# A recommendation tower on one core: a new order of head, turns 0 and 1 and last turn, and a third queue for the last reads of z

**Trace summary.** One profiled execution on the slowest core, in us unless ns is written; L12 is line 12 of the kernel. 1 busy time (PEld: TensorE's weight loads), 2 busy tenths in 40 slices (PEclk: granted clock), 3 DMA queues, 4 the chain that ended last, 5 costly groups with the idle time before them and its releaser, 6 DMA issues.

```text
span 359.6 us, 14584 instructions
## 1 busy us (share of the span) xinstructions
PE 325.3 (90%) x6336; PEld 304.4 (85%) x6336; DVE 266.3 (74%) x783; ACT 176.4 (49%) x280; POOL 247.9 (69%) x264
## 2 busy tenths in 40 slices
PE   0866799987999999999999999999999999997696
PEld 0856688876999999998999999998999999997585
DVE  3999978995988669867888678876985789712331
ACT  2555546372425645465445653564447453464214
POOL 4777777777777777777777777777777777775000
PEclk9999999996999999999999999999999999998999
DMA  8999533465422833273334632283326532441230
GB/s 192 265 256 243 150 107 120 128 203 157 114 74 95 227 81 98 67 244 104 102 72 160 188 98 71 66 249 95 94 71 209 139 97 67 145 100 48 67 80 0
DMA packets 33741, 46.26 MB, mean 129 GB/s; under 512 B 20300, under 2 KB 23628, under 8 KB 33677
## 3 DMA queue, kind: packets, MB, share of 16 engines
q1 hardware_dynamic: 24420, 27.49, 26.6%
q0 software_dynamic: 8192, 16.79, 17.6%
q10 hardware_dynamic: 1065, 1.04, 0.9%
HBM read 38.21 MB, written 7.09 MB: 126 GB/s over the span
## 4 chain that ended last, share of the span: by engine, by line
PE 70%; DVE 17%; DMA 5%; issue 4%; SPq 2%; ACT 1%; DVEq 0%
PE select_ps L688 34%; DVE onehot L541 12%; PE gram_ps L717 12%; PE mlp_ps L732 8%; PE turn_ps L702 7%; PE mlp_ps L744 4%; PE mlp_ps L734 3%; DVE tab_lo L514 2%; DMA ids_sb<-in_ids_cols 2%; SPq L279 1%; DMA z_dram<-gram_sb 1%; DMA half_dram<-gram_sb 1%; DMA late<-z_dram 1%; PE gram_ps L832 1%; DVE gram_sb L553 1%
## 5 line engine op out<-in xcount | busy, mean ns | idle before, releaser
L366 POOL DMA_INDIRECT rows_sb<-in_tbl,idx x256 | 247.0, 965 | 81.3 <-issue 76.6
L541 DVE TENSOR_SCALAR onehot<-ids_sb,row_ids_f 125x256 fp32r<-125x256 int32 x640 | 199.8, 383 | 19.7 <-DMA ids_sb<-in_ids_cols 13.9
L688 PE MATMUL select_ps<-onehot,tab_hi 125*128 125x256 f32 x640 | 166.7, 297 | 20.7 <-DVE tab_lo L514 10.8
L688 PE MATMUL select_ps<-onehot,tab_lo 125*128 125x256 f32 x640 | 159.8, 286 | 0.0
L688 PEld LDWEIGHTS select_ps<-onehot,tab_hi 125*128 125x128 f32 x640 | 124.5, 194 | 26.5 <-issue 21.4
L688 PEld LDWEIGHTS select_ps<-onehot,tab_lo 125*128 125x128 f32 x640 | 124.8, 195 | 0.0
L404 ACT COPY xt<-turn_ps 128x512 f32<-128x512 f32 (+1 forms) x65 | 79.5, 1227 | 28.8 <-PE turn_ps L702 25.6
L393 ACT COPY xt<-select_ps 128x256 f32<-128x256 f32 x50 | 33.8, 695 | 55.5 <-PE select_ps L688 44.9
L717 PEld LDWEIGHTS gram_ps<-xt 128*27 128x27 f32 x4096 | 43.8, 105 | 19.5 <-issue 10.8
L717 PE MATMUL gram_ps<-xt 128*27 128x27 f32 x4096 | 52.6, 193 | 8.0 <-issue 4.2
L702 PE MATMUL turn_ps<-ident,rows_sb 128*128 128x128 f32 x256 | 40.7, 282 | 0.0
(11 more groups left out here) (81 smaller groups left out, 272.8 us busy)
## 6 DMA issues: line engine op xcount, KB each, us to landing
ids_sb<-in_ids_cols SPq DMA_DIRECT2D x21, 384.0 KB
z_dram<-gram_sb SPq DMA_DIRECT2D x7, 864.0 KB, 4.4
rows_sb<-in_tbl,idx POOLq DMA_INDIRECT x256, 2.5
xt<-in_tbl SPq DMA_DIRECT2D x7, 448.0 KB
late<-z_dram SPq DMA_DIRECT2D x84, 26.0 KB
ids_sb<-in_ids_cols SPq DMA_DIRECT2D x17, 128.0 KB, 7.7
x_sb<-in_dense_t SPq DMA_DIRECT2D x8, 128.0 KB
late<-in_w SPq DMA_DIRECT2D x4, 256.0 KB
```

The source lines that it names most:

```text
L366: gp.indirect_dma_start(out=rows_sb[:, h % 2, f, :], out_offset=None, in_=gathered_tables[f], in_offset=bass.IndirectOffsetOnAxis(ap=idx[: ...
L541: ins = dve.tensor_scalar(onehot[:, (c0 + c) % RING, :], ids_sb[0:VP, n % 2, k % IDS_PART, :], row_ids_f[:, int(k == NS - 1), r:r + 1], No ...
L688: mm = pe.matmul(select_ps[:, s % 2, 0:COLS], tab[:, VAT[k] + r, :], onehot[:, (c0 + c) % RING, :], start=(r == 0 and tab is tab_hi), stop ...
```

**Starting point.**

| | before |
|---|---|
| median of 3 runs | 360.15 us (358.29 to 362.73) |
| the profiled execution | 361.37 us, span 359.6 us |
| TensorE matmul busy | 325.3 us, 90% of the span |
| VectorE busy | 266.3 us, 74% |
| GpSimd busy | 247.9 us, 69% |
| ScalarE busy | 176.4 us, 49% |
| HBM traffic | 126 GB/s over the span |

**Computes.**

```python
e = jnp.stack([tbl_0[ids[:, 0]], ..., tbl_25[ids[:, 25]]], axis=1)        # [2048, 26, 128]
combined = jnp.concatenate([dense_features[:, None, :], e], axis=1)       # [2048, 27, 128]
interactions = jnp.einsum('bfd,bgd->bfg', combined, combined)
iu, ju = jnp.triu_indices(27, k=1)
z = jnp.concatenate([dense_features, interactions[:, iu, ju]], axis=1)    # 128 + 351 columns
h = jnp.concatenate([z, dense_features], axis=1)                          # 607 columns
h = jnp.maximum(h @ W_top1 + b_top1, 0.0)                                 # 512
h = jnp.maximum(h @ W_top2 + b_top2, 0.0)                                 # 256
y = h @ W_top3                                                            # [2048, 1]
```

**Change tried.** The list of row numbers for the gathers is loaded in two pieces, the first half's ahead of all else. The loads of the head are issued by SyncE in another order, with the first table's among them, which ScalarE issued before. The ids have three buffers of three tables instead of two, and are loaded in parts of 1, 3, 3 and 3 tables. Loads of 117 rows of weights are cut into 112 and 5. The splits of the first three weight blocks move from the middle of turn 1 to the end of turn 0 (ScalarE) and the start of turn 1 (VectorE). At the end of turns 0 and 1 TensorE turns rows and selects in another order, and VectorE copies a Gram matrix before it waits for z. In the last turn both pieces of a Gram block come ahead of the first layer's blocks 0 and 1, and block 2 moves behind the last turned rows, between the last half's Gram pieces. Of the 15 reads of the last half's z, SyncE, ScalarE and GpSimd issue every third each. In the last layer 2, the two products with `h1_hi` come ahead of the wait for `h1_lo`.

```diff
-    PARTS = [(k, min(k + IDS_PART, NS)) for k in range(0, NS, IDS_PART)]
+    PARTS = [(max(k - IDS_PART, 0), k) for k in range(1, NS + 1, IDS_PART)]
...
             def load_weight(s, n, src, free_at):
                 if free_at:
                     sp.wait_ge(lo_ready, free_at)
-                sp.dma_start(weight_stage(s, n), src).then_inc(weight_in[s], DMA)
+                whole = n // 16 * 16
+                sp.dma_start(weight_stage(s, whole), src[0:whole, :]).then_inc(weight_in[s], DMA)
+                if whole < n:
+                    sp.dma_start(weight_stage(s, n)[whole:n, :], src[whole:n, :]).then_inc(weight_in[s], DMA)
...
-            sp.dma_start(idx[:, :, :], idx_in_order).then_inc(idx_in, DMA)
-            load_one(0)
-            load_one(1)
-            for k in range(1, NS):
+            sp.dma_start(idx[:, 0:1, :], idx_in_order[:, 0:1, :]).then_inc(idx_in[0], DMA)
+            for k in range(NS):
+                load_one(k)
                 load_table(k)
-                if k + 1 < NS:
-                    load_one(k + 1)
+                if k == 2:
+                    sp.dma_start(idx[:, 1:HALVES, :], idx_in_order[:, 1:HALVES, :]).then_inc(idx_in[1], DMA)
                 if k == 7:
                     load_x(0)
...
-            load_ids(1, 0)
-            load_ids(1, 1)
+            for n in range(3):
+                load_ids(1, n)
...
-                load_ids(i, 2)
+                load_ids(i, 3)
...
+                if i < LAST:
+                    load_ids(i + 1, 0)
...
                 if i < LAST:
-                    load_ids(i + 1, 0)
                     load_ids(i + 1, 1)
                 read_z(i - 1)
                 if i < LAST:
+                    load_ids(i + 1, 2)
                     load_x(i + 1)
...
             write_half(0)
             read_half(0, runs)
-            read_half(1, runs[0::2])
+            read_half(1, runs[0::3])
...
-            gp.wait_ge(idx_in, DMA)
             for h in range(HALVES):
+                if h < 2:
+                    gp.wait_ge(idx_in[h], DMA)
...
+            gp.wait_ge(z_split, LAST * 2)
+            gp.wait_ge(half_out[1], DMA)
+            for e0, n, c, p0 in runs[2::3]:
+                gp.dma_start(z_sb[p0:p0 + n, c, P:2 * P].rearrange("p (j q) -> p j q", j=NJ),
+                             bass.AP(tensor=half_dram.tensor, offset=half_dram.offset + P * F * QUAD + e0 * QUAD,
+                                     ap=[[(F + 1) * QUAD, n], [QUAD * F * QUAD, NJ], [1, QUAD]])
+                             ).then_inc(half_rest[c], DMA)
...
+                for e0, n, c, p0 in runs[1::3]:
...
-                    if i == 1 and k in (1, 2, 3, 5, 6, 8):
-                        weight_hi((1, 2, 3, 5, 6, 8).index(k))
+                    if i == 0 and k >= NS - ZC:
+                        weight_hi(k - (NS - ZC))
+                    if i == 1 and k in (4, 5, 7):
+                        weight_hi((4, 5, 7).index(k) + ZC)
...
                 copy_turned(2 * i + 1, 1)
                 if i >= 2:
                     result(i - 2)
+                copy_turned(2 * i + 1, 2)
                 if i == LAST:
                     layer1(i - 1, 0)
-                copy_turned(2 * i + 1, 2)
-                if i == LAST:
                     layer1(i - 1, 1)
-                    layer1(i - 1, 2)
                     copy_turned(2 * i + 1, 3)
                     copy_turned(2 * i + 1, 4)
+                    layer1(i - 1, 2)
                     act.wait_ge(gram_copied, 4 * TURNS)
                     act.dma_start(half_dram[1], gram_half[:, 1, :, :]).then_inc(half_out[1], DMA)
                     layer1(i - 1, 3)
...
-            src = selected_tables[0].rearrange("(p c) d -> p (c d)", c=VC[0])
-            act.dma_start(stage(0)[0:112, :], src[0:112, :]).then_inc(stage_in[0], DMA)
-            act.dma_start(stage(0)[112:VP, :], src[112:VP, :]).then_inc(stage_in[0], DMA)
...
                     place_x(0)
                 else:
                     make_onehot(i, 2)
+                    if i == 1:
+                        for c in range(ZC):
+                            weight(c)
                     copy_gram(2 * i - 2, 1)
                     place_x(i)
                     for k in range(3, NS):
-                        if i == 1 and k >= 4:
-                            weight(k - 4)
+                        if i == 1 and k in (5, 6, 7, 9):
+                            weight((5, 6, 7, 9).index(k) + ZC)
                         make_onehot(i, k)
                         if i >= 2 and k in (3, 6, 8, 9):
                             split_h1(i - 2, (3, 6, 8, 9).index(k))
                             copy_gram(2 * i - 1, 0)
                         if k == 8:
                             copy_gram(2 * i - 1, 1)
-                    if i == 1:
-                        weight(6)
                     split_x(i - 1)
                 if i < LAST:
                     make_onehot(i + 1, 0)
                     make_onehot(i + 1, 1)
+                copy_gram(2 * i, 0)
                 if i:
                     split_z(i - 1)
-                copy_gram(2 * i, 0)
...
+            copy_gram(2 * LAST, 1)
+            split_x_last()
             split_h1(LAST - 1, 0)
-            copy_gram(2 * LAST, 1)
             split_h1(LAST - 1, 1)
-            split_x_last()
+            copy_gram(2 * LAST + 1, 0)
             split_h1(LAST - 1, 2)
-            copy_gram(2 * LAST + 1, 0)
             copy_gram(2 * LAST + 1, 1)
             split_h1(LAST - 1, 3)
...
+                if i < 2:
+                    turn_rows(2 * i + 1, 0)
+                    grams(2 * i, 0, 0)
+                    select(i + 1, 0)
+                    turn_rows(2 * i + 1, 1)
+                    grams(2 * i, 0, 1)
+                    turn_rows(2 * i + 1, 2)
+                    return
                 grams(2 * i, 0, 0)
                 turn_rows(2 * i + 1, 0)
-                if i >= 2:
-                    layer2(i - 2, 1)
+                layer2(i - 2, 1)
                 grams(2 * i, 0, 1)
                 turn_rows(2 * i + 1, 1)
-                if i >= 2:
-                    result(i - 2)
+                result(i - 2)
                 if i < LAST:
                     select(i + 1, 0)
                     turn_rows(2 * i + 1, 2)
                 else:
+                    grams(2 * i, 1, 0)
+                    grams(2 * i, 1, 1)
+                    turn_rows(2 * i + 1, 2)
                     layer1(i - 1, 0)
-                    grams(2 * i, 1, 0)
-                    turn_rows(2 * i + 1, 2)
                     layer1(i - 1, 1)
-                    grams(2 * i, 1, 1)
-                    layer1(i - 1, 2)
                     turn_rows(2 * i + 1, 3)
                     turn_rows(2 * i + 1, 4)
...
                 for c in range(C1):
+                    pe.wait_ge(h1_hi_ready, LAST * C1 + c + 1)
+                    for m in range(C2):
+                        for n, w in enumerate((w2_hi, w2_lo)):
+                            pe.matmul(gram_ps[:, m, 0:COLS], w[:, c, m, :], h1_hi[:, c, :],
+                                      start=(c == 0 and n == 0), stop=False)
                     pe.wait_ge(h1_lo_ready, LAST * C1 + c + 1)
                     for m in range(C2):
-                        for n, (w, h) in enumerate(((w2_hi, h1_hi), (w2_hi, h1_lo), (w2_lo, h1_hi))):
-                            mm = pe.matmul(gram_ps[:, m, 0:COLS], w[:, c, m, :], h[:, c, :],
-                                           start=(c == 0 and n == 0), stop=(c == C1 - 1 and n == 2))
+                        mm = pe.matmul(gram_ps[:, m, 0:COLS], w2_hi[:, c, m, :], h1_lo[:, c, :],
+                                       start=False, stop=(c == C1 - 1))
                         if c == C1 - 1:
...
             grams(2 * LAST + 1, 0, 1)
+            layer1(LAST - 1, 2)
             grams(2 * LAST + 1, 1, 0)
             grams(2 * LAST + 1, 1, 1)
             layer1(LAST - 1, 3)
```

More of the change, by code:

```diff
@@ L20 @@
 IDS_PART = 3
+IDS_SLOTS = 3
 DMA = 16
@@ L92, in build_dlrm @@
     chunk_runs = [sum(r[2] == c for r in runs) for c in range(ZC)]
+    rest_runs = [sum(r[2] == c for r in runs[2::3]) for c in range(ZC)]
     SIZES = [VC[k] // 2 for k in range(NS) for h in range(2)] * TURNS
@@ L116, in build_dlrm @@
         x_sb = sb("x_sb", [P, 2, COLS])
-        ids_sb = sb("ids_sb", [P, 2, IDS_PART, COLS], I32)
+        ids_sb = sb("ids_sb", [P, IDS_SLOTS, IDS_PART, COLS], I32)
         row_ids = sb("row_ids", [VP, 2, max(VC)], I32)
@@ L158, in build_dlrm @@
         small_in = sem("small_in")
-        idx_in = sem("idx_in")
+        idx_in = [sem(f"idx_in{s}") for s in range(2)]
         stage_in = [sem(f"stage_in{s}") for s in range(STAGES)]
@@ L171, in build_dlrm @@
         x_placed = sem("x_placed")
-        ids_one = [sem(f"ids_one{s}") for s in range(2 * IDS_PART)]
-        ids_in = [sem(f"ids_in{s}") for s in range(2)]
+        ids_one = [sem(f"ids_one{k}") for k in range(NS)]
```

(49 more changed lines are left out.)

**After the run.** Faster: a run takes 0.68% less time than it did.

The changed kernel took 358.71 us (median of 14 runs) against 361.54 us for the kernel before on the same chip: ratio 0.9932, 95% interval 0.9907 to 0.9957. By the ratio that is about 2.5 us less, where 4.3 us were forecast. The profiled execution has a span of 357.5 us, 2.1 us less than before.

The account below looks back on a forecast made before the run. Two nearly meeting chains, TensorE and GpSimd's row gathers, were taken to set the end. The terms 3.1 + 1 + 0.6 - 1.4 + 1 = 4.3 us took 360.15 to about 355.8 us, range 352.6 to 358.6.

Parts of the forecast that it names:

- What remains of the head is 3.1 us of slack: Early part of TensorE: 6 to 8 us by itself, but unshortened gathers leave only TensorE's 3.1 us lag behind them.
- An earlier start of the gathers, about 1 us: Start of GpSimd's gathers: cutting the index list saves about 1 us of the 3.5 us wait for it.
- 0.6 us of ScalarE's copies leaves the path: End: ScalarE's last two copies take 1.08 us; with earlier groups done, about 0.6 us leaves the path.
- A block behind the last rows adds 1.4 us: Last turn: one layer-1 block moved behind the last rows adds 1.07 + 0.36 us, counted as 1.4 us lost.
- Third queue and last layer save 1 us: End: the third read queue and the reordered last layer save perhaps 1 us together.
- The slower way: Last reads and head: GpSimd's reads cost about 1.25 us each, last z chunk 4 us later, head delay 1 us: about 361 us.

Follow-up runs that it names:

- first z out of the way: Changed kernel with turn 2's x and ids loaded ahead of the first z reads, and its split and turn 0's block 0 two tables later: 361.35 us, ratio 0.9958.

**Why the prediction was wrong about the size and the place of the gain.**

The forecast was a small gain, 4.3 us, from 360.15 to 355.8 us. The gain was about 2.5 us (ratio 0.9932, 358.71 against 361.54 us). The forecast started from 360.15 us, the median of three runs; that of fourteen is 1.4 us higher, which is part of the miss in the time. The direction was right by luck, the mechanism was not: nearly all of the forecast gain stood on the head, which gave none that was measured, and the gain came from a place to which the sum gave nothing.

**The main cause is the new order of the last turn.** With this order alone the kernel took 359.93 us against 362.63 us (ratio 0.9945); with all else changed but it, the last layer and the last reads, 362.62 us (0.9995). The prediction had no term for the wait that it fills. Before, TensorE idled 1.91 us until the z that the last turn awaits was split, and the matmuls behind that wait ran at half clock. Worked out from the chain, the first three groups there took 2.27 + 0.64 + 0.81 = 3.72 us, where such groups take 1.07 + 0.36 + 0.67 = 2.10 us at full clock; so the wait cost 1.91 + 1.62 = 3.5 us in this trace. The new order puts ready Gram pieces and turned rows into the wait, and a new gap of 1.47 us takes some of it back. The Trainium skill, in "TensorE: Matmul & The Clock Gate", Part 1, says that TensorE's default state is the throttled one and that activity releases it; the trace agrees, with a granted clock of 0.52 from 327 to 330 us after the idle time and 1.00 in the changed kernel. The half clock does not follow every such wait: with the old last turn behind the new head the wait was 2.44 us, and the nine matmuls behind it took 1.33 us.

```profile
328.36 0.39 PE L749 MATMUL mlp_ps<-z_hi,w1z_hi 117*128 117x256 f32 x1 [2.44 <-DVE z_lo L604]
```

Which part of the new order brought how much is not settled by the time. With the first layer's block 0 alone put back into the wait's place the ratio was 0.9943 (0.9904 to 0.9982), which can't be told from the changed kernel's; in its trace the wait is back (2.3 us) and the last Gram matrix is copied 2.2 us later (341.14 against 338.98), which speaks for the wait.

**"What remains of the head is 3.1 us of slack."** This step failed. The forecast gave the head 4.1 of its 4.3 us: by itself it might bring 6 to 8 us, of which the gathers would leave 3.1 us, the distance between TensorE's last transposes and the last rows (334.6 against 331.5 us), and an earlier start 1 us. With the head and turns 0 and 1 alone changed, the kernel took 362.62 us against 362.63. The first fault is that there was hardly a lead to keep. At VectorE's first Gram copy of turn 2, just behind the reordered part and before any wait for gathered rows, the six traces with the new head stand at 93.35 to 94.63 us and the two with the old one at 94.46 and 94.95. The idle time of 3.3 us that the new order was to fill was no wait for z, as the forecast had read it: 2.31 us of it end without a releaser and 0.96 us with a copy of ScalarE's. Where the last turn's wait begins, all six traces with the new head are behind (325.1 to 325.9 us, the changed kernel 325.25) and the two with the old one ahead (324.5 and 324.7).

The second fault is the place of the slack, which is smaller before the end. In the kernel before, GpSimd issues the last gather of half 13 (turn 6's second) at 288.42 us. With the 2.5 us that the last gather of all took to land, its rows are there at about 290.9 (an estimate), and TensorE turns them at 291.22: some 0.3 us of slack. Engines in order of time (start us, us, instruction, idle before):

```profile
288.42 0.94 POOL L366 DMA_INDIRECT rows_sb<-in_tbl,idx  x1 [0.30 <-issue]
```

```profile
291.22 0.66 PE L702 MATMUL turn_ps<-ident,rows_sb 128*128 128x128 f32 x4
```

So a lead could be kept by about 0.3 us at that place, and not by 3.1. The forecast was right that the gathers cap a lead: with the head alone changed, TensorE was 1.5 us ahead at turn 6, waited 2.1 us for rows in all, and was 0.5 us late at turn 7. With 16 gathers left out it waited for none, but the time (ratio 0.9901, 0.9862 to 0.9939) does not settle what that is worth. The last transposes did move by 2.4 us, from 334.6 to 332.2, but by the last turn's order, which also takes block 2 (1.26 + 0.37 us) from ahead of them.

**"An earlier start of the gathers, about 1 us."** The gathers started 2.4 us earlier and ended 0.5 us earlier, as they took 8 ns more each on average. The half microsecond was not used at the end: the changed kernel waits for no rows in the last turn.

**"0.6 us of ScalarE's copies leaves the path."** This step held that the last two copies of turned rows would be shorter on the path, with earlier groups done. They were not. From the last transposes to the end of the copies it took 1.8 us before (334.6 to 336.43) and 1.9 us after (332.2 to 334.07), because ScalarE's copies now stand behind its block 1.

**"A block behind the last rows adds 1.4 us."** The block took 1.26 + 0.36 us there. In the same stretch a gap of 1.94 us shrank to 0.53 us, so that from the end of the copies to the last Gram copy it took 5.2 us before and 5.5 us after: 0.3 us more and not 1.4.

**"Third queue and last layer save 1 us."** No such saving shows. With two queues instead of three the ratio was 0.9936, with three 0.9932. From the last Gram copy to the end it took 18.0 us before and 17.9 us after. The third queue delayed the first chunk: it was split 2.88 us after ScalarE's first read with three queues, 2.53 us with two, 2.44 us before. GpSimd's reads cost 0.59 us each and not the 1.25 us of its gathers, but began 0.83 us late.

**The slower way** was a kernel of about 361 us, with GpSimd's reads costing as much as its gathers and a late head. The reads lost some 0.4 us at the first chunk, and the head alone lost nothing that the time shows.

What stays open: how the gain of the last turn divides between the filled wait and the moved block 2, and how much of the gathers' cap remains. The gaps inside the Gram pieces took back 1.47 us of the 3.5 us in the last turn; the traces say what they go with (last section), but no run moved it.

**What to carry to other kernels.**

Before a lead is counted, check at the first place behind the change that there is one, and that the idle time it fills is the wait that it is taken for. When a stream runs without a pause beside the engine that consumes it, look for the least slack between the two over the whole span, not at the last item: in these traces a larger lead was cut there. A wait on TensorE costs more than its length when the clock falls behind it, so work that is ready belongs there, even if it was planned for later. And a reordering is best priced part by part: here one part of several carried most of the gain.

**What the runs showed of the hardware.**

**Gaps in dense Gram pieces.** In the changed kernel and in four of the experiments TensorE stops in the last turn ahead of the last four matmuls of a Gram piece, with no releaser in the profile. With the order put back, where a wait of 2.3 us for z stands just ahead of those pieces, there is no such gap. A Gram piece is where TensorE runs through its instructions fastest, 64 matmuls and their 64 weight loads in 0.67 us. The traces hold the packets of the queues that load instructions; in the page of the changed kernel (packets, MB, share of 16 engines):

```profile
q8 instruction: 50, 0.82, 1.0%
```

Each of the five gaps ends 1.3 to 1.5 us after one of these packets of 16 KB ended, which the three waits for z do not:

| kernel | TensorE idle, us | until | us since the last such packet | next nine first-layer matmuls, us |
|---|---|---|---|---|
| changed | 1.47, gap | 328.36 | 1.33 | 1.07 |
| two queues for the last reads | 1.35, gap | 328.72 | 1.51 | 1.07 |
| before, with the new last turn alone | 1.64, gap | 327.92 | 1.44 | 1.92 |
| first z out of the way | 1.76, gap | 329.03 | 1.36 | 1.92 |
| 16 gathers left out | 2.38, gap | 328.54 | 1.47 | 1.92 |
| before | 1.91, for z | 326.38 | 3.77 | 2.27 |
| block 0 first again | 2.26, for z | 327.54 | 3.98 | 1.93 |
| new head alone | 2.44, for z | 328.36 | 4.61 | 1.33 |

Of all 31 gaps of TensorE over 0.3 us without a releaser, from 60 us on in the eight traces, 27 end 1.2 to 1.5 us after such a packet; the other four stand at about 68 us. Among them are the 2.31 and 1.88 us ahead of the first z, and the 1.94 us among the last half's Gram pieces that shrank to 0.53 us once block 2 stood between them. So they go with the loading of instructions; that it causes them is not shown, as no run moved it. The Trainium skill, in "Runtime: NRT & Kernel Launch", Instruction fetch mechanics, says that each engine's instructions are streamed in blocks of 256, fetched while it runs, at a cost that is mostly hidden; if these gaps are that fetch, it is not hidden here, by 0.3 to 2.5 us each.

**The clock after a gap.** Behind the gaps of 1.35 and 1.47 us, four transposes and then the nine matmuls of the next block ran at full clock, 1.07 us for the nine; behind those of 1.64, 1.76 and 2.38 us the nine took 1.92 us, close to the half clock of 1.2 GHz for most of them. The length of the idle time alone does not decide it: behind 2.44 us of waiting the nine took 1.33 us. So behind the five gaps a few tenths of a microsecond of idle time went with some 1.5 us of difference in the last turn, which may be part of the spread between executions of one kernel.
